# Value projections ahead of the first attention batch, and one sweep of scaled keys, in a cross-attention and expert kernel

### What is the reference?

```python
def xcond(q, k, v, tau, delta, Wq, bq, Wk, bk, Wv, bv, Wo, bo):   # 16 heads of 8
    qh = (q @ Wq.T + bq).reshape(B, L, H, E)
    kh = (k @ Wk.T + bk).reshape(B, S, H, E)
    vh = (v @ Wv.T + bv).reshape(B, S, H, E)
    scores = jnp.einsum('blhe,bshe->bhls', qh, kh)
    scores = scores * tau[:, None, None, :] + delta[:, None, None, :]
    a = jax.nn.softmax(scores / sqrt(E), axis=-1)
    out = jnp.einsum('bhls,bshd->blhd', a, vh).reshape(B, L, D)
    return out @ Wo.T + bo

def ffn(x, expert_sel, keys, values):                              # 64 experts, the best 4 of each row
    sel_val, sel_idx = top_k(sigmoid(xf @ expert_sel.T), 4)
    ...                                                            # gates[n, e]: sel_val where chosen, else 0
    h = jnp.einsum('nd,kde->nke', xf, keys)
    return jnp.einsum('nke,kev->nv', relu(h) * gates[:, :, None], values)

x = x + xcond(layernorm(x), ctx, ctx, tau, fside, ...)             # x: 4 x 512 x 128, ctx: 4 x 77 x 128
x = x + ffn(layernorm(x), expert_sel, keys, values)
```

### What was edited?

All four value projections are issued between the score products of batch 0's maxima, each to its own PSUM place; ScalarE copies them without the bias, and GpSimd adds the bias just before it spreads the values. The keys of batches 1 to 3 are projected in one sweep of four, ahead of the stacking of batch 0's queries, and VectorE scales all four ahead of the maxima; their high part is copied by ScalarE during the maxima and not between the shifts of the first loop, and VectorE's other steps on them (`delta_rows`, `low_keys`) come right behind the first maxima. The turned expert selection goes through another PSUM bank and is copied by ScalarE. One ScalarE copy (`dh`) changes places with the first norm.

```diff
+        other_keys = [psB[0][:, 0:(B - 1) * S], psB[1][:, 0:(B - 1) * S], psO[:, 0:(B - 1) * S], psM[:, 0:(B - 1) * S]]
+        value_place = [psO, psB[0], psM, psO]
 ...
             # GpSimd, spread_values(b)
                 pool.wait_ge(vt_sb, b + 1)
                 if b >= 2:
                     pool.wait_ge(o_ps, 2 * (b - 1))
+                pool.wait_ge(late_in, 16 * 3)
+                g.tensor_tensor(vt[:, b], vt[:, b], bv_bc[:].rearrange("p d -> p () d").broadcast_to([P, 3, D]), ALU.add
+                                ).then_inc(vt_biased, 1)
+                pool.wait_ge(vt_biased, b + 1)
 ...
             # ScalarE
+            norm1(0)
             act.wait_ge(delta_in, 16)
             a.copy(dh[3 * HR:P], delta_bc[3 * HR:P]).then_inc(dh_set, 1)
-            norm1(0)
 ...
             norm1(1)
+            def copy_values(b):
+                act.wait_ge(v_ps, b + 1)
+                a.copy(vt[:, b], value_place[b][:, 0:3 * D].rearrange("p (c d) -> p c d", c=3)).then_inc(vt_sb, 1)
+            copy_values(0)
+            copy_values(1)
+            act.wait_ge(selT_ps, 1)
+            a.copy(selT[:], psB[0][:, 3 * D:3 * D + NE]).then_inc(selT_sb, 1)
+            high_keys(1, 1, B)
+            copy_values(2)
+            copy_values(3)
             for n in range(B):
 ...
                 copy_shifts(n, k, 0)
-                if n == 0:
-                    high_keys(1, 1, B)
 ...
             # VectorE
             norm1_stats(1)
+            low_q(0)
+            for gi in range(NG):
+                scaled_keys(1, gi, 1, B, other_keys[gi])
             split_delta(1, 1, B)
-            low_q(0)
-            for gi in range(2):
-                other_keys(gi)
-            delta_rows(1, 1, B)
             dve.wait_ge(negm_zeroed, 2)
             maxima(0, 0, 0, 2 * T)
             split_max(0, 0)
-            for gi in range(2, NG):
-                other_keys(gi)
-            dve.wait_ge(late_in, 16 * 3)
-            dve.wait_ge(selT_ps, 1)
-            values(0)
+            delta_rows(1, 1, B)
+            low_keys(1, 1, B)
             low_q(1)
-            low_keys(1, 1, B)
-            v.tensor_copy(selT[:], psO[:, 3 * D:3 * D + NE]).then_inc(selT_sb, 1)
             norm1_stats(2)
-            maxima(1, 1, 0, 2)
-            values(1)
-            maxima(1, 1, 2, 4)
-            values(2)
+            maxima(1, 1, 0, 4)
             normalise(0, 0)
             norm1_stats(3)
-            maxima(1, 1, 4, 6)
-            values(3)
-            maxima(1, 1, 6, 2 * T)
+            maxima(1, 1, 4, 2 * T)
             split_max(1, 1)
 ...
             # TensorE
             project_q(0)
-            for gi in range(2):
-                other_keys(gi)
+            pe.wait_ge(ctxR_sb, 1)
+            for gi in range(NG):
+                project_k(gi, 1, B, other_keys[gi])
 ...
             stack_q(0, 0)
-            other_keys(2)
+            pe.wait_ge(ctxT_zeroed, 1)
             for u in range(2 * T):
                 scores_for_max(0, 0, u)
                 if u == 0:
-                    other_keys(3)
-                    pe.wait_ge(ctxR_sb, 1)
-                    pe.wait_ge(ctxT_zeroed, 1)
+                    pe.wait_ge(kTf_set, 2 * NG)
+                    project_v(0)
+                elif u == 1:
+                    pe.wait_ge(late_in, 16 * 3)
+                    t_.transpose(psB[0][:, 3 * D:3 * D + NE], sel_nat, ident[0:NE, 0:NE]).then_inc(selT_ps, 1)
+                    project_v(1)
                 elif u == 3:
-                    project_v(0)
+                    project_v(2)
                 elif u == 5:
-                    pe.wait_ge(late_in, 16 * 3)
-                    t_.transpose(psO[:, 3 * D:3 * D + NE], sel_nat, ident[0:NE, 0:NE]).then_inc(selT_ps, 1)
+                    pe.wait_ge(vt_sb, 1)
+                    project_v(3)
                 else:
-                    keep_busy(u, 1, psM)
+                    keep_busy(u, 1, psB[1])
 ...
+            pe.wait_ge(selT_sb, 1)
+            pe.wait_ge(vt_sb, 3)
             for n in range(B):
 ...
                 for u in range(2 * T):
                     if more:
                         scores_for_max(n + 1, 1 - k, u)
-                    if n == 0 and u in (1, 3, 5):
-                        b = (u + 1) // 2
-                        pe.wait_ge(mT_sb, NG)
-                        if b > 1:
-                            pe.wait_ge(vt_sb, b)
-                        project_v(b)
                     if 3 + u < NU:
                         scores(n, k, 3 + u, 4 + u)
```

More of the change, by code:

```diff
@@ L263, in block_kernel @@
         pint_set = sem("pint_set")
-        pflt_set = sem("pflt_set")
         hmask_set = sem("hmask_set")
@@ L287, in block_kernel @@
         vt_sb = sem("vt_sb")
+        vt_biased = sem("vt_biased")
         vb_set = sem("vb_set")
@@ L868, in _ @@
             dve.wait_ge(pint_set, 4)
-            v.tensor_copy(pflt[:, 0:4], pint[:, 0:4]).then_inc(pflt_set, 1)
-            dve.wait_ge(pflt_set, 1)
+            v.tensor_copy(pflt[:, 0:4], pint[:, 0:4]).then_inc(pint_set, 1)
+            dve.wait_ge(pint_set, 5)
             v.tensor_scalar(isd[:], pflt[:, 3:4], float(HG), None, ALU.is_equal).then_inc(isd_set, 1)
@@ L1133, in scaled_keys @@
             def scaled_keys(i, gi, b0, b1, place):
-                dve.wait_ge(kT_ps, NG + (gi // 2 + 1) * 2 if i else gi + 1)
+                dve.wait_ge(kT_ps, NG * i + gi + 1)
                 v.scalar_tensor_tensor(out=KTf[0:3 * HR, gi, b0 * S:b1 * S].rearrange("p (b s) -> p b s", s=S),
@@ L1368, in project_k @@
                           ).then_inc(kT_ps, 1)
-            def other_keys(gi):
-                project_k(gi, 1, B, psB[gi // 2][:, gi % 2 * 256:gi % 2 * 256 + 3 * S])
             pe.wait_ge(wkS_set, 1)
@@ L1378, in project_v @@
             def project_v(b):
-                place = psM if b else psO
+                place = value_place[b]
                 for c in range(2):
@@ L1427, in shift_rows @@
                 pe.wait_ge(split_lo, n + 1)
-                if n == 1:
-                    pe.wait_ge(vt_sb, B)
                 if n >= 2:
@@ L1463, in attend @@
                     else:
-                        pe.wait_ge(vt_sb, 1)
-                        pe.wait_ge(selT_sb, 1)
+                        pe.wait_ge(vt_sb, B)
                         pe.wait_ge(den_set, 4 * NG)
@@ L1555, in _ @@
                 if u == 0:
-                    other_keys(3)
-                    pe.wait_ge(ctxR_sb, 1)
-                    pe.wait_ge(ctxT_zeroed, 1)
+                    pe.wait_ge(kTf_set, 2 * NG)
[4 more added lines that the diff above has]
+                    project_v(1)
                 elif u == 3:
-                    project_v(0)
+                    project_v(2)
                 elif u == 5:
-                    pe.wait_ge(late_in, 16 * 3)
-                    t_.transpose(psO[:, 3 * D:3 * D + NE], sel_nat, ident[0:NE, 0:NE]).then_inc(selT_ps, 1)
-                else:
-                    keep_busy(u, 1, psM)
-            pe.wait_ge(ident_set, 2)
+                    pe.wait_ge(vt_sb, 1)
+                    project_v(3)
+                else:
+                    keep_busy(u, 1, psB[1])
+            pe.wait_ge(ident_set, 3)
             pe.wait_ge(kb_zeroed, 2)
-            pe.wait_ge(ident_set, 3)
+            pe.wait_ge(selT_sb, 1)
+            pe.wait_ge(vt_sb, 3)
             for n in range(B):
@@ L1583, in _ @@
                     keep_busy(0, 4, psA[:, 0])
-                if n == 0:
-                    pe.wait_ge(kTf_set, 2 * NG)
                 scores(n, k, 0, 2)
```

### What did one profiled run look like?

The page is one execution under the profiler, slowest core; times in us unless marked ns, Lnnn a source line. Parts: engine busy times, 40 slices in busy tenths (PEclk is TensorE's granted clock), DMA queues, the critical chain, the costliest instruction groups (busy, mean ns, idle before and its releaser), DMA issues.

```text
span 273.2 us, 7572 instructions
## 1 busy us (share of the span) xinstructions
PE 199.9 (73%) x2386; PEld 165.1 (60%) x2387; DVE 188.5 (69%) x676; ACT 136.6 (50%) x356; POOL 172.5 (63%) x253
## 2 busy tenths in 40 slices
PE   1887899998959887989679999979999994000000
PEld 1554588878949776875347888868888893000000
DVE  6879447635886968828869987766787784775222
ACT  1660864496457625540566967658677673000000
POOL 6591481804462477878777777717777777777760
PEclk9999689999999997999899999999999998555555
DMA  5899999990000011111165788748887866333220
GB/s 132 304 405 301 289 292 291 345 350 1 2 0 1 22 48 48 50 38 58 33 193 185 238 247 245 250 132 279 252 265 238 272 192 191 80 84 90 68 67 10
DMA packets 28505, 45.01 MB, mean 165 GB/s; under 512 B 4779, under 2 KB 10047, under 8 KB 28479
## 3 DMA queue, kind: packets, MB, share of 16 engines
q1 hardware_dynamic: 23615, 36.24, 41.1%
q0 software_dynamic: 4096, 8.40, 11.3%
q10 hardware_dynamic: 768, 0.04, 0.2%
HBM read 22.65 MB, written 22.02 MB: 164 GB/s over the span
## 4 chain that ended last, share of the span: by engine, by line
PE 36%; POOL 24%; DVE 17%; issue 9%; DMA 6%; ACT 4%; POOLq 0%; SPq 0%; DVEq 0%; ACTq 0%
POOL sorted_rows L561 14%; POOL qs L657 9%; PE psO L1473 8%; PE psB L1646 5%; DVE mx L918 4%; PE psA L1637 3%; PE psM L1668 2%; PE psA L1422 2%; PE psO L1668 2%; PE psA L1409 2%; PE psB L1647 2%; DMA result_rows<-Vb 2%; DVE st L880 2%; PE psM L1494 2%; DMA PT<-in_ctx_dram 2%
## 5 line engine op out<-in xcount | busy, mean ns | idle before, releaser
L561 POOL DMA_INDIRECT sorted_rows<-xn_sb,slots x64 | 65.0, 1015 | 22.4 <-issue 18.6
L1296 DVE COPY PT<-keys_sb 128x128 f32 x224 | 37.8, 240 | 10.5 <-issue 9.4
L1473 PEld LDWEIGHTS psO<-Vb,PT 128*128 128x128 f32 x320 | 40.1, 192 | 2.4 <-DVE a_sb L938 1.1
L1473 PE MATMUL psO<-Vb,PT 128*128 128x128 f32 x320 | 41.0, 276 | 0.4 <-DVE a_sb L938 0.4
L657 POOL DMA_INDIRECT PT<-result_rows,slots x32 | 30.3, 948 | 15.3 <-issue 9.1
L1647 PE MATMUL psB<-PT 128*64 128x64 f32 x512 | 38.3, 227 | 0.0
L1646 PE MATMUL psB<-PT 128*64 128x64 f32 x512 | 37.6, 226 | 0.2 <-DVE PT L1296 0.2
L657 POOL DMA_INDIRECT qs<-result_rows,slots x32 | 30.5, 952 | 9.8 <-issue 9.4
L1646 PEld LDWEIGHTS psB<-PT 128*64 128x64 f32 x512 | 33.1, 137 | 5.6 <-issue 5.3
L1647 PEld LDWEIGHTS psB<-PT 128*64 128x64 f32 x512 | 33.6, 137 | 0.0
L918 DVE TENSOR_REDUCE mx<-psA 128x8 f32<-128x616 f32 x32 | 24.6, 794 | 11.8 <-PE psA L1422 11.8
(11 more groups left out here) (220 smaller groups left out, 459.7 us busy)
## 6 DMA issues: line engine op xcount, KB each, us to landing
sorted_rows<-zero SPq DMA_DIRECT2D x32, 256.0 KB, 4.5
result_rows<-Vb SPq DMA_DIRECT2D x32, 256.0 KB
PT<-sorted_rows SPq DMA_DIRECT2D x16, 256.0 KB
Ks<-sorted_rows SPq DMA_DIRECT2D x16, 256.0 KB
sorted_rows<-xn_sb,slots POOLq DMA_INDIRECT x64, 2.3
out_dram<-xn SPq DMA_DIRECT2D x16, 64.0 KB, 1.7
x_sb<-in_x_dram SPq DMA_DIRECT2D x2, 256.0 KB, 3.9
x_sb<-in_x_dram SPq DMA_DIRECT2D x1, 512.0 KB, 5.7
```

What stands on the lines that cost most here:

```text
L561: g.indirect_dma_start(out=xs[:, :], out_offset=bass.IndirectOffsetOnAxis(ap=slots[:, j:j + 1], axis=0), in_=xn2_sb[:, j // TOPK, :], in_o ...
L1296: ins = v.tensor_copy(ke[k][:, (h * CH + j) * P:(h * CH + j + 1) * P], keys_sb[:, bass.ds(es[j], 1), :].rearrange("p a d -> p (a d)"))
L1473: ins = t_.matmul(psO[:, t * P:(t + 1) * P].rearrange("p (a c) -> p a c", c=PC), PT[0][:, v, t * P:(t + 1) * P], cols, start=(j == 0 and t ...
```

### How long did it take before?

| what | before |
|---|---|
| median of three executions | 276.03 us |
| the profiled execution | 274.93 us, its span in the trace 273.2 us |
| granted TensorE clock, mean over the span | 0.896 of full speed |
| busy share: TensorE matmuls, VectorE, GpSimd, ScalarE | 73%, 69%, 63%, 50% |
| chain that ended last: TensorE, GpSimd, VectorE, issue, DMA, ScalarE | 36%, 24%, 17%, 9%, 6%, 4% |
| first maxima of batch 0 on VectorE (L918) | from 19.11 to 25.85 us |

### What was predicted before the run?

From 19 to 52 us a chain alternating between VectorE's maxima, ScalarE's copies and TensorE was to bound it. Terms -0.96, -1.63 and +2.0 gave together -0.6 us, the clock -0.8 on average: 274.6 us, range 272.4 to 276.8.

### What happened to the run time?

The edit saved 0.73% of the run time.

| | before | after |
|---|---|---|
| median of 20 executions | 275.52 us (273.64 to 276.94) | 273.31 us (271.59 to 276.5) |
| ratio, 95% interval | | 0.9927 (0.9901 to 0.9952) |
| the profiled execution, its span | 274.93 us, 273.2 us | 272.35 us, 270.6 us |
| mean granted clock of the profiled execution | 0.896 | 0.908 |

The change is worth 0.73%, some 2.0 us; the medians differ by 2.2 us. In the profiled executions the lead is read stage by stage. Each column is the time in us at which the step begins or ends in the trace, and the lead is before minus after. Queries, like keys, are held as a high and a low part; the stacking is the eight products that bring both parts of a batch into the layout of the score products; a scatter is GpSimd's write of rows to their sorted places in DRAM.

The account below looks back on a forecast made before the run.

Parts of the forecast that it names:

- the swapped copy and norm: Danger named: first norm delays the delta copy and VectorE; with full-cost scores and a falling clock, 277.5 us.
- The high keys: ScalarE's copy of the high keys leaves the chain between the shifts and batch 1's queries: -0.96 us.
- Values out of the loop: First attention batch: two of three value projections (0.45 + 0.37 us each) leave the chain, -1.63 us; the third already hides.
- Values into the maxima: Projections of 0.82 us behind steps 0, 1 and 5 of the first maxima delay the scores: +2.0 us.
- GpSimd, which idled there, can take it: VectorE's value bias work was off the chain and could move to GpSimd, idle there; no size given.
- The clock: Denser TensorE before the gap behind the maxima might keep batch 1's stacking at full clock: about even odds, -0.8 us average.

### Why was the prediction right, and where its terms were not?

The forecast was 274.6 us, a little faster, and the kernel took 273.31 us against 275.52 (ratio 0.9927, 0.9901 to 0.9952): the direction and the range hold, and several terms of the sum do not. **The main cause of the gain is the rearranged keys' work, not the moved value projections.** With the keys' part alone (one sweep of scaled keys, the delta split of batches 1 to 3 behind batch 0's low queries, the high keys copied during the maxima, the first norm ahead of the delta copy) the kernel took 0.9933 of the time before (0.9904 to 0.9963). With the value projections' part alone it took 1.0049 (1.0015 to 1.0082).

Before, the chain of waits went through two steps of that delta split (`PT`) into batch 0's low queries (`ql`):

```profile
14.08 0.80 DVE PT L1148
...
14.90 0.40 DVE PT L1151
...
15.34 0.76 DVE ql L910
```

- **Left out: the earlier start.** The sum had no term for the new order on VectorE. Before, the other batches' delta split (0.80 + 0.40 us) stood in front of batch 0's low queries, on the chain. With the keys' part alone the low queries began at 14.11 us and not 15.34, the first score product at 17.20 and not 18.45, and the last maximum ended at 24.67 and not 25.85. This 1.2 us is the larger half of what that kernel had gained by the first scatter (2.14 us). Not all of it is the split: the low queries need the copied queries, which were ready at 14.35 us before (13.66 + 0.69) and at 13.88 us there, so by these rows some 0.24 us come from the earlier copy. No run moved the split alone. The forecast even named the swapped copy and norm as a danger. It was none: with the whole change, batch 0's queries were copied at 13.18 us and not 13.66, though the context had arrived 0.5 us later.
- **The high keys: right in the chain, not shown in the total.** The copy was to save 0.96 us between the shifts and the queries. Put back alone, it lengthened that stretch by 0.98 us and delayed the first scatter by 0.77 us, of which 0.23 us were left at the last scatter, and the kernel took 272.98 us, no more than with the whole change.
- **Values out of the loop: too small.** Two projections of 0.82 us were to save 1.63 us. With projections put back into the loop, the stretch grew from 7.26 to 9.28 us and the whole lead went (ratio 1.0001). The score product behind each projection had taken 0.43 us and not 0.24, which the row of the projection alone doesn't show; the term was 2.0 us.
- **Values into the maxima: too large.** Estimated at 2.0 us, they cost 1.1 us from the first score product to the last maximum (8.5 us against 7.4; with the keys' part alone 7.5).
- **"GpSimd, which idled there, can take it": this step failed.** It idled in the first batch, but the bias of batch 3 is added at 72.68 us, beside VectorE's one-hot product, which then took 1.10 us and not 0.42. This gave back 0.68 us of the lead. With the bias added near 38 us the product took 0.43 us. The Trainium skill ("SBUF — State Buffer", section "Who interferes with whom") says that a VectorE instruction with two inputs in SBUF contends with a GpSimd instruction that reads SBUF. The trace agrees: both slowed, the product from 0.42 to 1.10 us and the bias from 1.01 to 1.97 us.
- **The clock: mis-sized, and its reason not settled.** The gain was to come at even odds, 1.8 us or nothing, from a denser TensorE. In the profiled execution the stacking ran at the clock of 1.00, but saved about 1.05 us (2.73 against 3.78 us up to the third score product) and not 1.8, because ScalarE's copies then set the pace. Density alone did not hold the clock: with three discarded projections added between the maxima of the kernel before, TensorE was busy for the whole 4 us up to 28 us, and the clock fell to 0.50 all the same. Of eight profiled kernels, the six with three more projections between the first maxima kept the clock behind them in four cases, and the two without lost it in both. That is one execution of each, so whether density raises the odds stays open.

In the profile the terms close: up to the first normalisation, +0.21 at the last maximum, -1.00 to the low queries, -1.05 in the stacking and -1.88 in the loop make -3.72 us; the one-hot product returns 0.68 us. That the total came near is in part luck: the forecast saved 1.4 us, the medians 2.2. The missing start (1.2 us) and the maxima priced 0.9 us too dear lie on one side, the one-hot product (0.68 us) on the other, and 1.05 us of the profile's lead is the clock of two single executions.

What stays open: the two halves don't add up. 1.0049 x 0.9933 is 0.998, and the whole change measured 0.9927. With the value part alone the last two keys are still projected between the maxima, and its executions had a mean granted clock of 0.896 against 0.903 for those of before beside them; how much either is worth was not separated. Steps under 1 us are also hard to follow to the end: from the first scatter to the last the eight profiles take between 85.5 and 87.2 us, in no order of what was changed ahead of it.

### What carries over to other kernels?

Moving an instruction out of a paced loop pays only if the place it goes to has slack on the engine that paces that place: here the loop gained 1.9 us, and the maxima and the one-hot product took 1.8 us of it back. Look for work of later batches that stands in front of the first batch's chain in one engine's program order; putting 1.2 us of it behind was mostly a matter of order here, and it is the largest step that the trace of the keys' part shows. When work goes to an idle engine, check every call of the moved helper and what its neighbour does then, not only the first.

### What was not expected of the hardware?

Whether the clock falls behind the first maxima differs between kernels whose TensorE program is the same up to there. In the profiles of the whole change, and of the same kernel with the bias of batches 2 and 3 added early, the windows from 28 to 36 us stand at 1.00; with projections put back only later in the loop it fell to 0.59, from 28 us on. The projection of the queries then took 1.93 us, on the chain, where it took 1.13 us with the whole change, and the third score product came 7.74 us behind the turning of the maxima and not 6.93: 0.81 us for the fall. With the high keys' copy put back into the first loop it stayed up across a window in which TensorE was busy for 0.47 of 2 us.

The profiles fall to 0.50 in other places too: near 104 and 140 us with the whole change, near 32, 105 and 136 us before. So an execution's mean clock doesn't tell where it fell: it is 0.908 in the profile of the whole change and in the one with projections put back, which alone of the two fell behind the first maxima. Of the whole change's executions, nine had a mean granted clock of 0.903 to 0.909 and spans of 269.8 to 271.2 us; the others had 0.886 to 0.898 and 271.5 us or more. The profiled one is of the first kind, so its lead of 2.6 us is larger than the medians' 2.2 us. The 47 executions of the kernel before that were taken beside the experiments had 0.891 to 0.916, with a mean of 0.902 against 0.901 for the whole change, so the mean clock gives no sign that the clock is part of the gain.

The Trainium skill ("TensorE: Matmul & The Clock Gate", section "What's actually happening") has the clock follow how busy TensorE was shortly before. The traces agree in that behind the first maxima it fell only after a thinly filled stretch (0.54 to 0.84 us of 2), but stretches as thin kept it elsewhere (0.83 of 2, and 0.50); which of two executions loses it stays open.
